# A fused AdaLN, state-space stand-in and feed-forward kernel: order of the start-up work changed (embedding rows, weight loads, block 1's normalisation)

### What is the reference?

```python
emb = silu(t) @ ada_w + ada_b                       # 64 x 768: shift, scale, gate
norm = layernorm(x) * (1 + scale) + shift           # per row of t; masked
fwd = gelu(norm @ ssm_w1 + ssm_b1) @ ssm_w2 + ssm_b2
bwd = gelu(norm @ bwd_w1 + bwd_b1) @ bwd_w2 + bwd_b2    # the two flips cancel
x = x + gate_msa * where(m, fwd + bwd, 0)
ff_ada = silu(t) @ ffada_w + ffada_b                # shift_mlp, scale_mlp, gate_mlp
ff_norm = layernorm(x) * (1 + scale_mlp) + shift_mlp
out = x + gate_mlp * (gelu_tanh(ff_norm @ ff_w1 + ff_b1) @ ff_w2 + ff_b2)
```

### Which lines change?

Both rows of the second embedding are made ahead of block 0's first product: the shift row ahead of block 0's first transposes, where three warming matmuls stood, the bias of the scale row between the two halves of the transposes, and the scale row behind them. The warming matmuls at the very start become seven instead of six. The transfers are put in another order: the shift part and the scale part of `ffada_w` are loaded apart and earlier, with x of block 1 between them, the second half of w1 comes behind them, and w2 behind the gate parts and x of block 2. ScalarE now copies `rows[0]` and rounds the second half of w1, and rounds the first half of w2 later, with block 1's `n_high` between the two halves. VectorE takes block 1's statistics ahead of block 0's `n_low` and divides block 1's head right behind centring. GpSimd's subtractions keep their places for w1, and both of w2 stand behind block 1's shift.

```diff
-WARM = (6, 3)
+WARM = 7
...
             load_ada(0, 1, 2, ada_w, s_ada[0])
             load_ada(0, 0, 1, ada_w, s_ada0)
-            for h in range(2):
-                load_weights(w1[0], ssm_bwd_w1, h, s_w1l[0])
+            load_ada(1, 0, 1, ffada_w, s_ada[1])
+            load_weights(w1[0], ssm_bwd_w1, 0, s_w1l[0])
             sp.wait_ge(s_brow0, 2)
             sp.dma_start(brow[0:1, 2:4, :].rearrange("p m d -> p (m d)"), ada_rows[:, 2 * D:]).then_inc(s_brow[1], 16)
-            load_ada(1, 0, 2, ffada_w, s_ada[1])
-            for h in range(2):
-                load_weights(w2[0], ssm_bwd_w2, h, s_w2l[0])
             load_x(1, 1)
+            load_ada(1, 1, 2, ffada_w, s_ada1)
+            load_weights(w1[0], ssm_bwd_w1, 1, s_w1l[0])
             load_ada(0, 2, 3, ada_w, s_adag[0])
             load_ada(1, 2, 3, ffada_w, s_adag[1])
             load_x(2, 0)
+            for h in range(2):
+                load_weights(w2[0], ssm_bwd_w2, h, s_w2l[0])
...
             split_lo(w1_lo[0], w1[0], w1_hi[0], 0, s_whi, 1)
-            split_lo(w1_lo[0], w1[0], w1_hi[0], 1, s_whi2, 1)
-            split_lo(w2_lo[0], w2[0], w2_hi[0], 0, s_whi, 2)
+            split_lo(w1_lo[0], w1[0], w1_hi[0], 1, s_whi, 2)
             reciprocal_std(1, 1)
             add_shift_tail(1)
-            split_lo(w2_lo[0], w2[0], w2_hi[0], 1, s_whi, 3)
+            split_lo(w2_lo[0], w2[0], w2_hi[0], 0, s_whi, 3)
+            split_lo(w2_lo[0], w2[0], w2_hi[0], 1, s_whi, 4)
...
             split_first(w1_hi[0], w1[0], s_w1l[0], 0)
+            act.wait_ge(s_norm, 1)
+            nc.scalar.activation(rows[0][:], ps_h[:, 2:4, 0:D], ACT.Copy).then_inc(s_rows, 1)
             n_high(0, 0)
+            split_first(w1_hi[0], w1[0], s_w1l[0], 1)
+            gelu(0, 0, 0, 0)
+            over_std_tail(1)
+            gelu(0, 0, 0, 1)
+            gelu(0, 0, 0, 2)
             split_first(w2_hi[0], w2[0], s_w2l[0], 0)
-            gelu(0, 0, 0, 0)
-            gelu(0, 0, 0, 1)
+            n_high(1, 1)
             split_first(w2_hi[0], w2[0], s_w2l[0], 1)
-            over_std_tail(1)
-            gelu(0, 0, 0, 2)
             gelu(0, 0, 0, 3)
-            n_high(1, 1)
...
-            nc.vector.tensor_copy(rows[0][:], ps_h[:, 2:4, 0:D]).then_inc(s_rows, 1)
-            dve.wait_ge(s_w1l[0][1], 16)
-            nc.vector.tensor_copy(weight_half(w1_hi[0], 1), weight_half(w1[0], 1)).then_inc(s_whi2, 1)
+            tile_stats(1, 0, 1)
             n_low(0, 0)
-            tile_stats(1, 0, 1)
             dve.wait_ge(s_stat, 2)
             variance(1, 1, centred=False)
             dve.wait_ge(s_rows, 1)
             centre_scale(1, range(HEAD, NT), scale1[0])
-            g_low(0, 0, 0)
             centre_scale(1, range(HEAD), scale1[0])
             dve.wait_ge(s_T, 1)
             over_std_shift_head(1, shift[0])
+            g_low(0, 0, 0)
             g_low(0, 0, 1)
+            tile_stats(2, 0, 0, tiles=(0, 1))
             g_low(0, 0, 2)
-            tile_stats(2, 0, 0, tiles=(0, 1))
-            g_low(0, 0, 3)
             n_low(1, 1)
             tile_stats(2, 0, 0, tiles=(2, 3))
             dve.wait_ge(s_stat, 3)
             variance(2, 0, centred=False)
+            g_low(0, 0, 3)
...
             pe.wait_ge(s_brow[1], 16)
             bias_row(1, 0)
+            embed(embed_rows(1)[0], 1, 0, s_ada[1], biased=True)
             pe.wait_ge(s_id, 1)
-            keep_warm(WARM[1])
             transposes(0, early=True, first=True, tiles=range(HEAD))
+            bias_row(1, 1)
             transposes(0, early=True, first=True, tiles=range(HEAD, NT))
-            embed(embed_rows(1)[0], 1, 0, s_ada[1], biased=True)
+            embed(embed_rows(1)[1], 1, 1, s_ada1, biased=True).then_inc(s_emb, 1)

             for c in range(HC):
...
                 first_product(0, 0, 0, c, first=True)
-            bias_row(1, 1)
-            embed(embed_rows(1)[1], 1, 1, s_ada[1], biased=True).then_inc(s_emb, 1)
             transposes(1, early=True)
```

More of the change, by code:

```diff
@@ L112, in build @@
         s_ada0 = sem("ada_shift_loaded")
+        s_ada1 = sem("ffada_scale_loaded")
         s_adag = [sem(f"ada_gate_loaded{f}") for f in range(2)]
@@ L149, in build @@
         s_whi = sem("first_halves_hi_ready")
-        s_whi2 = sem("second_half_of_w1_hi_ready")
         s_cent = sem("early_centred_scaled_pair_ready")
@@ L808, in _ @@
             pe.wait_ge(s_warm, 1)
-            keep_warm(WARM[0])
+            keep_warm(WARM)
             pe.wait_ge(s_hot, 3)
```

### What did one profiled run look like?

How to read it: one execution, slowest core, us unless ns; L and a number is a source line. 1 busy time by engine, 2 the same in 40 slices (tenths; PEclk the granted TensorE clock), 3 DMA queues, 4 the chain that set the end, 5 groups by cost and what they waited for, 6 DMA issues and landing times.

```text
span 211.3 us, 3690 instructions
## 1 busy us (share of the span) xinstructions
PE 205.9 (97%) x1321; PEld 184.7 (87%) x1321; DVE 176.1 (83%) x370; ACT 133.9 (63%) x233; POOL 124.4 (59%) x96
## 2 busy tenths in 40 slices
PE   7899999999999999999999999999999999999993
PEld 3578898998989899898989899898989989898993
DVE  7799999899799897899999897979889796462645
ACT  4369687929578494968779292956839294735400
POOL 3466385658391925949593946839294774617140
PEclk9999999999999999999999999999999999999999
DMA  6998830000000000000000000020202002020205
GB/s 203 343 405 286 275 121 0 5 0 0 0 3 0 3 0 0 0 0 0 3 0 0 0 5 0 0 102 2 99 0 99 0 16 83 0 99 0 99 3 199
DMA packets 5201, 12.96 MB, mean 61 GB/s; under 512 B 706, under 2 KB 1090, under 8 KB 5188
## 3 DMA queue, kind: packets, MB, share of 16 engines
q1 hardware_dynamic: 5042, 12.72, 16.4%
q10 hardware_dynamic: 146, 0.07, 0.2%
HBM read 8.60 MB, written 4.19 MB: 61 GB/s over the span
## 4 chain that ended last, share of the span: by engine, by line
PE 94%; DMA 2%; DVE 1%; SPq 1%; issue 0%; DVEq 0%
PE ps_o L792 43%; PE ps_h L774 42%; PE ps_n L757 7%; DMA adaw<-ada_w 2%; PE ps_o L737 2%; PE ps_n L792 1%; PE ps_h L737 1%; DVE norm L582 0%; SPq L209 0%; DVE norm L637 0%; DVE norm L633 0%; DVE gated L718 0%; PE ps_o L731 0%; DVE X L724 0%; SPq L199 0%
## 5 line engine op out<-in xcount | busy, mean ns | idle before, releaser
L269 POOL TENSOR_TENSOR gated<-gated,gateb 128x512 f32<-128x512 f32 x30 | 49.1, 1637 | 60.5 <-DVE gated L550 60.4
L439 ACT ACTIVATE ps_h<-ps_h,cond 128x512 f32<-128x512 f32 x64 | 42.3, 661 | 53.1 <-PE ps_h L774 50.3
L792 PE MATMUL ps_o<-w_hi,g_hi 128*128 128x256 f32 x252 | 72.4, 287 | 0.0
L792 PE MATMUL ps_o<-w_hi,g_lo 128*128 128x256 f32 x252 | 71.3, 283 | 0.0
L792 PE MATMUL ps_o<-w_lo,g_hi 128*128 128x256 f32 x252 | 71.3, 283 | 0.0
L774 PE MATMUL ps_h<-n_hi,w_hi 128*128 128x512 f32 x128 | 50.2, 392 | 0.0
L774 PE MATMUL ps_h<-n_hi,w_lo 128*128 128x512 f32 x128 | 50.0, 391 | 0.0
L792 PEld LDWEIGHTS ps_o<-w_lo,g_hi 128*128 128x128 f32 x252 | 48.4, 192 | 0.1
L792 PEld LDWEIGHTS ps_o<-w_hi,g_hi 128*128 128x128 f32 x252 | 48.3, 192 | 0.1
L792 PEld LDWEIGHTS ps_o<-w_hi,g_lo 128*128 128x128 f32 x252 | 48.3, 192 | 0.0
L543 DVE TENSOR_TENSOR g_lo<-ps_h,g_hi 128x512 fp32r<-128x512 f32 x64 | 42.2, 682 | 7.0 <-ACT g_hi L442 6.7
(11 more groups left out here) (72 smaller groups left out, 196.6 us busy)
## 6 DMA issues: line engine op xcount, KB each, us to landing
X<-x SPq DMA_DIRECT2D x7, 512.0 KB, 5.6
y<-X SPq DMA_DIRECT2D x7, 512.0 KB, 2.6
w<-ssm_bwd_w SPq DMA_DIRECT2D x4, 256.0 KB, 5.6
w<-ff_w SPq DMA_DIRECT2D x4, 256.0 KB, 6.3
adaw<-ada_w SPq DMA_DIRECT2D x3, 256.0 KB, 4.9
X<-x SPq DMA_DIRECT2D x2, 256.0 KB, 3.1
adaw<-ffada_w SPq DMA_DIRECT2D x1, 512.0 KB, 5.7
b2s<-b SPq DMA_DIRECT2D x1, 384.0 KB, 8.0
```

The costliest lines, as they stand in the source:

```text
L269: nc.gpsimd.tensor_tensor(half, half, gateb[f][:].unsqueeze(1).broadcast_to([P, 2, D]), ALU.add).then_inc(s_upd, 1)
L439: nc.scalar.activation(ps_h[:, c, :], ps_h[:, c, :], func, bias=b1s[:, f * HC + c:f * HC + c + 1]).then_inc(s_gelu, 1)
L792: ins = nc.tensor.matmul(dst, g[:, c, t * P:(t + 1) * P], w[:, c, :], start=(c == 0 and n == 0), stop=(c == HC - 1 and n == 2))
```

### How fast was the old version?

| | before |
|---|---|
| time, median of 3 runs | 213.0 us (212.84 to 213.57) |
| the profiled execution's own time | 213.13 us |
| its span | 211.3 us |
| TensorE matmul (PE) busy | 205.9 us, 97% of the span |
| weight load (PEld) busy | 184.7 us, 87% |
| VectorE (DVE) busy | 176.1 us, 83% |
| ScalarE (ACT) busy | 133.9 us, 63% |
| GpSimd (POOL) busy | 124.4 us, 59% |
| chain that ended last | PE 94%, DMA 2%, DVE 1%, SPq 1% |
| granted TensorE clock, mean | 0.998 |

### What was predicted before the run?

TensorE, busy 97% of the span, was taken to set the end through its chain from 10.45 us on. 1.29 us leaving it less 0.3 us of waiting gave about 1.0 us: 212.0 us, range 211.4 to 213.0.

### Faster or slower?

Change in run time: -0.75%.

The changed kernel takes 211.71 us (median of 11 runs, 211.28 to 212.56) against 213.09 us before (212.84 to 213.64): ratio 0.9925, 95% interval 0.9906 to 0.9943, so 1.4 us less.

The account below looks back on a forecast made before the run.

Parts of the forecast that it names:

- the slot of the shift row: Behind block 0's transposes: the scale row replaces the shift row, also 0.86 us, so the first product starts at about the same time.
- TensorE's 0.66 us wait for the norm's tail: At block 0's transposes: the moved bias, 0.43 us, fits into the 0.66 us in which TensorE waits for the norm tail.
- 0.3 us of waiting at block 2's transposes: Transposes would come at 28.8 us, GpSimd's shift for block 2 end at 29.18; TensorE would wait some 0.3 us.
- hardly earlier, perhaps 0.1 us: VectorE's statistics and centring of block 2 would move forward by perhaps 0.1 us under the new order.
- 1.29 us leave the chain: Between block 0's first product and block 1's transposes: bias and scale row, 0.43 + 0.86 us of TensorE, move ahead.
- The way to the other side: Before block 0's first product: scale weights land over a microsecond late, TensorE waits, gain gone at 213.2 us; no change 0.28.
- The estimate of 10.5 to 11.4 us: Landing time of the scale part of the second embedding's weights, against its use at 11.1 us.
- 6.6 us to landing: Longest time assumed from a weight load's issue to landing, with the weight loads' last issue at 4.8 us.

### Why was the prediction right, and which of its terms were off?

**The main cause.** The bias and the scale row of the second embedding, 0.43 + 0.86 = 1.29 us of TensorE, left the chain between block 0's first product and block 1's transposes, and block 1's norm was ready early enough for TensorE to go on at once. With 0.14 us that TensorE no longer waits inside those transposes, less 0.08 us by which that product ends later, the gate rows behind them start 1.35 us earlier (18.67 against 20.02 us). The time fell by 1.4 us, from 213.09 to 211.71 us, against 212.0 us forecast. With only that row and its bias put back behind the product the kernel took 213.02 us beside 213.27 us before, and the gain was gone.

**Where the row went it cost little, as forecast.** The prediction put the scale row into the slot of the shift row behind block 0's transposes, and the bias into TensorE's 0.66 us wait for the norm's tail. In the trace that wait is down to 0.17 us. With the row put back TensorE stood 0.78 us in that slot, waiting for ScalarE to round the transposed norm (`n_hi`); with the row in it the first product starts only 0.11 us later behind the transposes.

**The term that was mis-sized: 0.3 us of waiting at block 2's transposes.** The prediction took 1.29 - 0.3, about 1.0 us, on the ground that VectorE would centre block 2 hardly earlier, perhaps 0.1 us. It centred it 0.66 us earlier (22.93 against 23.59 us), because block 1's `n_lo` ahead of it on VectorE (the low part of the transposed norm) moved forward by 0.84 us (19.86 against 20.70 us) with block 1's transposes, though one more `g_lo` (the low part of a gelu) now stands between the two. GpSimd's shift for block 2 then ended at 28.51 us, 0.26 us ahead of the transposes, where a wait of 0.3 us had been forecast. The place was chosen rightly: with 1.39 us of other VectorE work put ahead of that centring TensorE waited 0.72 us there, and the time was 212.77 us beside 213.34 us before.

**The step that was missing: the row pays only if block 1's norm comes earlier too.** The prediction let 1.29 us leave the chain by TensorE's new order alone, and spoke of the other engines only where they give something back. With TensorE's new order and the loads for it, but the old order on the other engines, the kernel took 213.40 us beside 213.27 us before: TensorE waited 0.51 us for the head of block 1's norm (two tiles, finished by VectorE) and 0.48 us for its tail (two tiles, divided by ScalarE and finished by GpSimd). That the change also made this norm earlier, by 1.39 us at VectorE and 1.16 us at GpSimd, the prediction did not work out; that its 1.29 us held is to that extent luck. The new orders of VectorE and of ScalarE have little room:

- the tail: with ScalarE dividing it behind the second gelu of block 0 instead of the first, TensorE waited 0.44 us for it, and the kernel took 212.23 us;
- the head: with VectorE dividing it behind one more `g_lo`, 0.75 us later when counted from the start of block 0's first product, the first of its two divisions ran into GpSimd's shift of the tail and took 1.53 us instead of 0.48; TensorE waited 0.85 us, and the kernel took 212.74 us.

**The way to the other side did not occur.** The prediction feared that the scale part of the second embedding's weights would land late and stop TensorE ahead of the first product. It landed near 10.6 us, about 0.4 us ahead of its use, and no embedding matmul of the changed kernel waits for a transfer in the trace. The estimate of 10.5 to 11.4 us held, but its 6.6 us to landing belong to a feed-forward weight load issued behind 22 us; the four loads of the start took at most 6.2 us in the kernel before.

**Left open.** The 0.4 us of margin for that load is one trace's. What the loads' new order, w2's later split and GpSimd's order add by themselves was not tried. On the chips of the experiments the kernel before stood at 213.27 to 213.34 us, and the time differences there (0.5 to 1.0 us for the partial versions) agree with the traces only within their intervals of about 0.2% either way; the waits are read from the traces, one profiled execution each.

### What carries over to other kernels?

When work is moved off the critical engine's chain, ask at once who must be ready earlier for it: here 1.29 us moved alone gave nothing, and gave its full amount once the other engines had the next block's norm ready earlier. Follow an earlier release through all that hangs on it before a give-back is put into the sum, since the engine that would be late may be released earlier itself. And a place where the critical engine waits for a conversion (0.78 us here) takes small independent matmuls almost for free: 0.86 us of them cost 0.11 us.

### What did the runs show of the hardware?

A VectorE instruction with two inputs from SBUF can stand still for most of a GpSimd instruction that started just before it. A 128x256 scalar_tensor_tensor that takes 0.48 us took 1.53 us when it started 0.06 us behind a GpSimd addition of 1.29 us, and 0.48 us again in the same place once the addition was put behind it. The other way round GpSimd is the one that is slower: its addition took 1.54 us in the kernel before, starting at 17.77 us while VectorE divided until 18.18 us, and 1.28 us where VectorE's divisions had ended before it started. The Trainium skill, page "SBUF — State Buffer", section "Who interferes with whom", says that a VectorE instruction with two inputs from SBUF contends with a GpSimd instruction that reads SBUF, and that the order of issue, not the shape of the operation, decides who is blocked. The traces agree: 1.53 us for VectorE as the late-comer against 0.48 us alone, and 1.54 against 1.28 us for GpSimd.

A very small VectorE operation can be held up as well. The 128x4 tensor_scalar of block 1's variance took 0.17 us in the kernel before, with GpSimd idle, and 0.75 us in the changed kernel, where it started at 13.45 us inside a GpSimd subtraction that ran from 12.89 to 14.18 us. It ended at 14.20 us. That the subtraction is the cause was not tried by an experiment.
